# Basis chunks of four adjacent rows in 8 KB runs, with the formed weight rows stored in the matching order

## The diff under test

Position p of the 128 rows of a block was written as p = 8u + 2j + c; it is now p = 8u + 4c + j. So chunk c of unit u took rows c, c+2, c+4 and c+6, each 2 KB long and 2 KB apart, and it now takes four adjacent rows, one run of 8 KB per partition. In SBUF the chunk lies as before, and matmuls, evacuation and the numbers of DMAs are the same. The strip j of `wevac` now holds rows j and j+4 of the unit, so its store goes to two places of `w_dram`, 16 KB each, in place of one of 32 KB. The loads of `wrl` read the same order of bytes as before.

```diff
-    w_dram = [nc.dram_tensor(f"w_dram{l}", (CS // 2, 4, 2 * R * ISUB, H), F32, kind="Internal").ap() for l in range(2)]
+    w_dram = [nc.dram_tensor(f"w_dram{l}", (CS // 2, 2, 4, R * ISUB, H), F32, kind="Internal").ap() for l in range(2)]
...
                 rows = basis[layer].rearrange("b (s i) o -> (b s) i o", s=ISUB)\
-                    .rearrange("p (u j c) o -> c p u j o", j=4, c=2)[c.mod(2)]
+                    .rearrange("p (u c j) o -> c p u j o", j=4, c=2)[c.mod(2)]
...
                 for j in range(4):
                     if u.i is None:
-                        dst_rows = w_dram[layer][u.k, j]
+                        dst_rows = w_dram[layer][u.k, :, j]
                     else:
-                        dst_rows = w_dram[layer][bass.ds(u.times(1), 1), j].rearrange("u m o -> (u m) o")
+                        dst_rows = w_dram[layer][bass.ds(u.times(1), 1), :, j].rearrange("u c m o -> (u c) m o")
...
                     sp.dma_start(wrl[rows, :, :].bitcast(F32),
-                                 w_dram[st.layer].rearrange("u j (c m) o -> (u j c) m o", c=2)[rows]).then_inc(s_wl, 16)
+                                 w_dram[st.layer].rearrange("u c j m o -> (u c j) m o")[rows]).then_inc(s_wl, 16)
```

## What the kernel has to compute

```python
NUM_RELATIONS, NUM_BASES, HIDDEN = 2, 30, 512
w = jnp.einsum('rb,bio->rio', att, basis)      # basis: 30 x 512 x 512, once per layer
x_j = x[col]
for r in range(NUM_RELATIONS):
    gate = jax.nn.sigmoid(x_j @ gate_w[r, :, 0])
    msgs.append(gate[:, None] * x_j @ w[r])
msg = jnp.where((edge_type == 0)[:, None], msgs[0], msgs[1])
agg = jax.ops.segment_sum(msg, row, num_segments=x.shape[0])
return agg + x @ root + bias
```

## Baseline

| what | us |
|---|---|
| median of three runs | 1627.95 |
| span of the profiled execution | 1621.2 |
| PE busy | 1557.5 (96%) |
| DVE busy | 889.8 (55%) |
| ACT busy | 748.1 (46%) |
| POOL busy | 433.0 (27%) |

### One profiled run, no edit

One profiled execution on the slowest core, in us unless ns is written; L12 is line 12 of the kernel. 1 busy time (PEld: TensorE's weight loads), 2 busy tenths in 40 slices (PEclk: granted clock), 3 DMA queues, 4 the chain that ended last, 5 costly groups with the idle time before them and its releaser, 6 DMA issues. The chain is left out here.

```text
span 1621.2 us, 24004 instructions
## 1 busy us (share of the span) xinstructions
PE 1557.5 (96%) x7903; PEld 1203.9 (74%) x7903; DVE 889.8 (55%) x2181; ACT 748.1 (46%) x1219; POOL 433.0 (27%) x570
## 2 busy tenths in 40 slices
PE   6999999989998999999999899999999999999998
PEld 4676666777786767767888676777777777777777
DVE  5555686867742333346665356555555555655553
ACT  3333334656641112124665435555455545554552
POOL 4762232467743000000567431011001100110000
PEclk9999999999999999999999999999999999999999
DMA  8999999587758999997777683442244324422201
GB/s 227 277 283 280 301 302 313 177 214 129 126 79 232 305 285 275 277 288 220 182 131 131 113 215 69 128 105 80 79 128 101 84 78 127 103 81 78 91 27 46
DMA packets 96838, 274.25 MB, mean 169 GB/s; under 512 B 13990, under 2 KB 14004, under 8 KB 89058
## 3 DMA queue, kind: packets, MB, share of 16 engines
q1 hardware_dynamic: 72498, 204.10, 41.0%
q0 software_dynamic: 24240, 68.93, 23.1%
HBM read 179.82 MB, written 92.76 MB: 168 GB/s over the span
## 5 line engine op out<-in xcount | busy, mean ns | idle before, releaser
L974 ACT ACTIVATE th<-bank 128x512 fp32r<-128x512 f32 x158 | 94.5, 599 | 299.9 <-PE bank L1222 293.1
L1202 PE MATMUL bank<-tth,w1h 128*128 128x512 f32 (+1 forms) x400 | 164.8, 412 | 1.4 <-ACT gel L1120 1.4
L1202 PE MATMUL bank<-w2h,gth 128*128 128x512 f32 x395 | 158.3, 401 | 0.7 <-DVE gtl L1744 0.7
L1202 PE MATMUL bank<-ttl,w1h 128*128 128x512 f32 (+1 forms) x400 | 156.5, 391 | 0.0
L1202 PE MATMUL bank<-tth,w1l 128*128 128x512 f32 (+1 forms) x400 | 155.3, 388 | 0.0
L1202 PE MATMUL bank<-w2l,gth 128*128 128x512 f32 x395 | 154.5, 391 | 0.0
L1202 PE MATMUL bank<-w2h,gtl 128*128 128x512 f32 x395 | 153.8, 389 | 0.0
L1507 DVE SCALAR_TENSOR_TENSOR tl<-bank,th 128x512 fp32r<-128x512 f32 x79 | 54.4, 691 | 156.1 <-ACT th L974 150.2
L1202 PE MATMUL bank<-root2h,th 128*128 128x512 f32 x316 | 133.1, 421 | 6.2 <-DVE tl L1507 3.7
L1202 PE MATMUL bank<-root1h,th 128*128 128x512 f32 x316 | 132.5, 419 | 6.8 <-DVE yout L1536 5.1
L1202 PE MATMUL bank<-root2l,th 128*128 128x512 f32 x316 | 125.9, 399 | 0.0
(11 more groups left out here) (212 smaller groups left out, 3635.6 us busy)
## 6 DMA issues: line engine op xcount, KB each, us to landing
basis_t<-in_gnn_basis SPq DMA_DIRECT2D x64, 896.0 KB
xin<-in_x SPq DMA_DIRECT2D x39, 512.0 KB
xin<-y SPq DMA_DIRECT2D x39, 512.0 KB
zr<-in_x SPq DMA_DIRECT2D x19, 1024.0 KB, 4.9
out<-zr SPq DMA_DIRECT2D x19, 1024.0 KB, 3.9
y<-yout SPq DMA_DIRECT2D x37, 512.0 KB
zr<-z POOLq DMA_DIRECT2D x18, 1024.0 KB, 8.0
z<-yout SPq DMA_DIRECT2D x34, 512.0 KB
```

The source lines that it names most:

```text
L974: act.activation(th_a[:, s, :], tpb[s][:], f).then_inc(s_hi, 1)
L1202: ins = pe.matmul(out_ap, a(k), b(k), start=first, stop=last)
```

## On the chip

Run time went up by 0.93%.

The changed kernel takes 1642.18 us (median of four runs, 1639.38 to 1644.98), beside 1627.31 us for the kernel before. The ratio is 1.0093, with a 95% interval of 1.0066 to 1.0119: it is slower by about 15 us. The profiled executions have spans of 1638.4 us and 1621.2 us, a difference of 17.2 us.

What follows compares the result with a forecast made beforehand. TensorE was taken to bound the kernel where the change acts, with the DMA engines full too. 1627.95 us less about 2.5 us of shorter waits gave 1625.5 us, range 1617 to 1632 us.

Steps and rivals of the forecast that it cites:

- The basis in 8 KB runs saves 10 to 19 us of DMA time, and 2 to 5 us of the kernel: Basis loads in the node walks: 8 KB pieces save 5 to 10% of about 191 us; little reaches the end.
- The split store keeps its 2 KB rows and lies off the path: Store of the formed weight rows: it keeps 2 KB rows and lies off the path, with no time in the sum.
- the stated way to a slower kernel: Node walks: 8 KB pieces or unevenly loaded engines delay node transfers; waits grow a third, about 1634 us; chance of slower 0.18.
- The three waits of TensorE that make up the 18.6 us: Waits DMA can explain: 8.0 us for node output, 6.1 for the normalised tile, 4.5 for the second layer's first rows.

## Review

### Why the prediction was wrong

The prediction was 1625.5 us, within a range of 1617 to 1632 us. The kernel took 1642.18 us against 1627.31 us before, a ratio of 1.0093 (1.0066 to 1.0119).

The main cause: the new order of the weight rows in memory makes the target of each of the 128 stores 2 blocks of 8 rows, where it was 16 adjacent rows, and such a store runs on two DMA engines in place of sixteen. The page shows it in the packets under 512 B, which fell from 13990 to 12198, by 128 x 14. The two engines are then late with their parts of the node loads and stores: the last two of the sixteen completion increments of such a transfer come 3.7 us behind the fourteenth, where it was 0.9 us, and VectorE, and through it TensorE, waits for them. Of the 17.2 us between the two profiled executions, 14.3 us are lost by the time the last basis product begins (749.8 against 735.5 us). With the store changed alone, and the basis loaded as before, the kernel took 1642.94 us (ratio 1.0105, 1.0044 to 1.0166). With the basis loads changed alone it took 1621.9 us (0.9963, 0.9939 to 0.9986).

- **"The basis in 8 KB runs saves 10 to 19 us of DMA time, and 2 to 5 us of the kernel": right in direction, with sizes a little off.** With the basis loads alone the hardware queue's share went from 41.0% of 1621.2 us to 40.5% of 1618.4 us, which is 664.7 to 655.5 us of all sixteen engines: 9.2 us less. That figure is a weak measure of a gain, as it also fell, to 40.0% of 1641.0 us or 656.4 us, with the store changed alone, where the kernel was slower. The kernel gained 0.37% of 1627 us, or 6 us (2 to 10 by the interval).
- **"The split store keeps its 2 KB rows and lies off the path": this step failed.** It looked at the size of the pieces and at who waits for the store, and not at how the store is shared out. The packets of 2 KB are the same, but a store of 32 KB now puts 16 KB on each of two engines, where it put 2 KB on each of sixteen. Over 128 stores each of the two carries 2048 KB in place of 256 KB, if they are the same two each time. The hardware queue moves 204.10 MB in 0.41 x 16 x 1621.2 = 10635 us of engine time, 19.2 KB a microsecond, so the 1792 KB more (1.835 MB) are, as an estimate, 96 us more work on two engines. It falls within some 480 us, since the first layer's last basis product begins at 270.3 us, and not at about 310 us as said with the profile before. No compute engine waits for this store. SyncE does so twice, before it loads the rows back, for 14.1 us in all against 6.3 us, but with stores to 32 places on sixteen engines it waited 10.6 us and nothing was lost. What the step missed is that the loads and stores of node tiles need the same engines, and are complete only with their slowest part: on average 10.6 us after the issue in the change, and 8.4 us before.
- **"A third more on waits of 18.6 us would give about 1634 us" (the stated way to a slower kernel): the wait was the right one, its cause was not.** It was ascribed to larger basis pieces and to the eight partitions of a chunk that are loaded apart from the other 112; the run that has both of these and the old store is the fastest of all. The three waits of TensorE that make up the 18.6 us came to 19.6 + 8.8 + 2.8 = 31.2 us, two thirds more and not a third. What grew was the wait of VectorE for stores of the node output, from 20.3 to 53.7 us, and with it TensorE's wait for VectorE, from 8.0 to 19.6 us. TensorE's busy time rose by 5.2 us as well, of which the prediction had nothing. Its mean granted clock was 0.989 against 0.991, which is within what runs of the kernel before show among themselves (0.985 to 0.993), so that part stays open.
- **What else could be meant by "the store" was taken apart.** Its two places: with each strip stored by two DMAs of eight rows to the same places, the changed kernel took 1629.23 us (1.0017, 0.9994 to 1.0039). Its issue: in the kernel before, stores of 8 x 2 rows, with 673 ns to an issue against 626 ns in the change, gave 1628.95 us (1.0023, 0.9996 to 1.005). Its shape: stores of 16 x 2 half rows with gaps, to 32 places, gave 1626.34 us (0.9996, 0.997 to 1.0022). The number of engines is what these kernels differ in: 16 completions per store cost nothing, 8 cost little if anything, and 4 (1647.03 us, 1.0128) and 2 cost over 1%.
- **Open:** why four engines cost as much as two. With four, a node load or store is complete after 9.7 us, and with two (the store alone) after 11.0 us, and up to the last basis products the loss is smaller (12.4 us against 15.3 us). By the first product of the feed-forward part the two are level (991.6 and 991.5 us, 975.1 before), and the intervals of their times overlap. No record shows which DMA engine an increment comes from, or how busy a single one is; that the two late parts of a node transfer are those on the two engines of the store is read from their number. Why the change with each strip stored by two DMAs is 7 us slower than the basis loads alone was not tried either.

The Trainium skill, "DMA: Bandwidth & Descriptors", section "Why a DMA increments its semaphore by 16 and not by 1", has the rule for the number of engines, the largest up to 16 that divides the slowest dimension above one on both sides. The traces agree in every store tried: 16, 8, 4 and 2 completions for slowest dimensions of 16, 8, 4 and 2 on the side of `w_dram`. The same section says that it is the lowest-numbered engines that are used; no run here shows which ones they were.

### What to carry to other kernels

When a change moves the layout of a buffer in memory, read the outermost dimension of every DMA that touches it, on both sides, and not only the length of its runs: here a transfer that became 2 x 8 rows in place of 16 ran on two engines. The count of packets under 512 B on the page told it at once: it holds 16 to each such DMA when all engines take part. Such a transfer need not be waited for to cost time, as it delays the large transfers that share its engines. To have the gain of the 8 KB runs (6 us) here, the store would have to stay at sixteen rows in one place and the rows be put in order elsewhere; that was not tried.

### What the runs showed of the hardware that was not expected

- A mean DMA share near 1.0 did not mean that no more could be moved: from 540 to 620 us it was 0.97 to 1.01 before, yet 1792 KB more on each of two engines, some 96 us of their time by the queue's mean rate (an estimate), cost the kernel only 15 us. And a lower mean share (0.90 from 580 to 620 us after) went with a slower kernel: the mean over sixteen engines hides an uneven load, which shows in the increments of each transfer (fourteenth after 6.9 us, last after 10.6 us).
- Four times longer pieces bring little: the 64 basis chunks in 8 KB pieces, in place of 2 KB, with 96838 - 73798 = 23040 packets fewer, took 9.2 us off the 664.7 us of the hardware queue and about 6 us off the kernel.
- An issue of a store takes 411 ns for 16 rows in one place, 378 ns for 16 x 2 half rows in 32 places, 626 ns for 2 x 8 rows, 628 ns for 4 x 4 rows, 673 ns for 8 x 2 rows and 295 ns for 8 rows in one place (medians). The longest of these, 8 x 2 rows, cost the kernel little if anything (1.0023, 0.9996 to 1.005).
